# Feed-forward and message stage moved inside the attention loop of a two-layer graph network; norm roots in nine steps

### Which function is being tuned?

```python
h = relu(layernorm(x))
# layer 0: attention over edges, then feed-forward
q, k, v = split(layernorm(h) * ga + ba) @ Wqkv + bqkv       # 8 heads of 32
e = exp(q[src] . k[dst] * SCALE - shift[dst])
agg = segment_sum(v[src] * e, dst) / segment_sum(e, dst)
x1 = h + agg
y  = gelu((layernorm(x1) * gr + br) @ W_in + b_in) @ W_out + b_out   # 256 -> 1024 -> 256
x  = x + x1 + y
# layer 1: messages of 8 relations
h1 = relu(layernorm(x))
h_all = h1 @ W[r]  for r in 0..7                            # (N, 8, 256)
z = gelu(segment_sum(h_all[src, edge_type], dst) + h1 @ loop_w + h_bias + h1)
out = x + layernorm(z) * gamma + beta
```

### What does the change do?

The middle stage's own block is gone. Its work for block m (of the first 22, `TOGETHER`) is done within a pair of attention visits: normalization, the two feed-forward products and GELU in the even visit, statistics of the result and the eight relation products in the odd one. Two visits run first without it; one block goes with the last visit, two come behind the loop. Chunks of five are gone, so the moving side of the first product is 128 columns, not 384 and 256. PSUM is shared anew: one bank for all turned indicators (TURN), one for the sums of every visit (AGG), two for the node block (BX, BY). The last two message evictions, VectorE's before, go to ScalarE. The clearing of `rel` and its stores run inside the loop. The inverse root takes nine steps instead of fourteen and a separate addition of eps; the edge loop uses it too.

```diff
-        def rsqrt(own, var, r, t):                      # plus one step for var + EPS
-            own.did(nc.vector.tensor_scalar(t.bitcast(I32), var.bitcast(I32), 1, None, ALU.logical_shift_right))
-            own.wait()
-            own.did(nc.vector.tensor_scalar(r.bitcast(I32), t.bitcast(I32), -1.0, float(0x5F3759DF), ALU.mult, ALU.add))
-            own.wait()
-            for _ in range(3):
-                own.did(nc.vector.tensor_tensor(t, r, r, ALU.mult))
-                own.wait()
-                own.did(nc.vector.tensor_tensor(t, t, var, ALU.mult))
-                own.wait()
-                own.did(nc.vector.tensor_scalar(t, t, -0.5, 1.5, ALU.mult, ALU.add))
-                own.wait()
-                own.did(nc.vector.tensor_tensor(r, r, t, ALU.mult))
-                own.wait()
+        def root(own, var, h, t, r):
+            own.did(nc.vector.tensor_scalar(h, var, 0.5, 0.5 * EPS, ALU.mult, ALU.add))
+            own.wait()
+            own.did(nc.vector.tensor_scalar(t.bitcast(I32), h.bitcast(I32), 1, None, ALU.logical_shift_right))
+            own.wait()
+            own.did(nc.vector.tensor_scalar(r.bitcast(I32), t.bitcast(I32), -1.0, float(HALF_ROOT), ALU.mult, ALU.add))
+            own.wait()
+            for _ in range(3):
+                own.did(nc.vector.scalar_tensor_tensor(out=t, in0=r, scalar=r, in1=h, op0=ALU.mult, op1=ALU.mult))
+                own.wait()
+                own.did(nc.vector.scalar_tensor_tensor(out=r, in0=t, scalar=1.5, in1=r, op0=ALU.subtract, op1=ALU.mult))
+                own.wait()
...
 # SyncE: visits of a pair, with a block's loads and stores
+                with sp.Fori(0, TOGETHER) as m:
+                    v = 2 * (n0 + m)
+                    sp.wait_ge(att_out, 16 * v + 16)
+                    sp.nop(nofuse=True)
+                    load_block(m)                        # att block -> sums
+                    visit(v, 0)
+                    sp.dma_start(rel[bass.ds(m * P, P), :], zero).then_inc(rel_zeroed, 16)
+                    visit(v + 1, 1)
+                    store_messages(m, 0)                 # one message buffer in the loop
...
 # ScalarE, even visit
+                def visit_hidden(v, u, m):
+                    indices(v + 1, 1 - u)
+                    weights(v, u, 0)
+                    take(v - 1, 1 - u)
+                    y_features(m)
+                    weights(v, u, 1)
+                    weights(v, u, 2)
+                    gelu(m, 0)                           # four of 128x128
+                    gelu(m, 1)
+                    indicators(v + 1, 1 - u)
+                    weights(v, u, 3)
 # ScalarE, odd visit
+                def visit_messages(v, u, m):
+                    indices(v + 1, 1 - u)
+                    weights(v, u, 0)
+                    take(v - 1, 1 - u)
+                    relu(m)
+                    h1_features(m)
+                    weights(v, u, 1)
+                    keep_messages(m, 0)                  # 128x512 from PSUM
+                    weights(v, u, 2)
+                    keep_messages(m, 1)
+                    keep_h1(m)
+                    indicators(v + 1, 1 - u)
+                    keep_messages(m, 2)
+                    weights(v, u, 3)
+                    keep_messages(m, 3)
...
 # TensorE
+                def across(n, v, u, hid=None, out_of=None):
                     pe.wait_ge(indT_ready, v + 3)
                     keys(n, v, u, 0)
+                    turn(v, u)
+                    if hid is not None:
+                        feed(hid)
+                    if out_of is not None:
+                        message(out_of, 2)
                     add_up(v - 1, 1 - u, 2)
                     keys(n, v, u, 1)
                     add_up(v - 1, 1 - u, 3)
+                    if out_of is not None:
+                        message(out_of, 3)
                     carry(v - 1, 1 - u)
...
+                def visit(i, u, hid=None, out_of=None):
                     v = 2 * i + u
+                    if hid is not None:
+                        turn_y(hid)                      # waits for yn_ready
                     keys(i, v, u, 2)
+                    if hid is not None:
+                        hidden(hid, 0)
+                    if out_of is not None:
+                        turn_h1(out_of)                  # waits for h1_ready
+                        message(out_of, 0)
                     add_up(v, u, 0)
                     keys(i, v, u, 3)
+                    if hid is not None:
+                        hidden(hid, 1)
+                    if out_of is not None:
+                        message(out_of, 1)
                     add_up(v, u, 1)
+                    across(i + u, v + 1, 1 - u, hid, out_of)
...
 # VectorE
+                def prepare(m):
+                    dve.wait_ge(sums_in, 16 * m + 16)
+                    h_b = hs[:, bass.ds(m * D, D)]
+                    mid.did(nc.vector.tensor_scalar(rec, sums[:, D:AW], TINY, None, ALU.max))
+                    mid.wait()
+                    mid.did(nc.vector.reciprocal(rec, rec))
+                    mid.wait()
+                    s_h = sums[:, 0:D].rearrange("p (h d) -> p h d", d=DH)
+                    mid.did(nc.vector.tensor_tensor(s_h, s_h, rec.unsqueeze(2).broadcast_to([P, H, DH]), ALU.mult))
+                    mid.wait()
+                    nc.vector.tensor_tensor(h_b, h_b, sums[:, 0:D], ALU.add).then_inc(x1_ready, 1)
+                    dve.wait_ge(x1_ready, m + 2)
+                    dve.nop(nofuse=True)
+                    mid.did(nc.vector.bn_stats(stp, h_b))
+                    mid.wait()
+                    dve.nop(nofuse=True)
+                    mid.did(nc.vector.bn_aggr(mvp, stp))
+                    mid.wait()
+                    root(mid, mvp[:, 1:2], vp, tp, rp)
+                    dve.wait_ge(y_turned, m + 1)
+                    nc.vector.tensor_scalar(yn, h_b, mvp[:, 0:1], rp, ALU.subtract, ALU.mult).then_inc(yn_ready, 1)
+                def statistics(m):
+                    x_b = xs[:, bass.ds(m * D, D)]
+                    dve.wait_ge(ff_psum, m + 1)
+                    dve.wait_ge(x_ready, m + 1)
+                    nc.vector.tensor_tensor(x_b, x_b, ps[:, BY, 0:D], ALU.add).then_inc(ff_taken, 1)
...
+                    root(mid, mvf[:, 1:2], vf, tf, rf)
+                    nc.vector.scalar_tensor_tensor(out=nf, in0=mvf[:, 0:1], scalar=-1.0, in1=rf,
+                                                   op0=ALU.mult, op1=ALU.mult).then_inc(st_ready, 1)
+                def visit(i, u, ahead=None, behind=None):
...
                         if j == 1:
                             to_window(i + u, v + 1, 1 - u)
+                        if j == 0 and ahead is not None:
+                            prepare(ahead)
+                        if j == 0 and behind is not None:
+                            statistics(behind)
+                with dve.Fori(0, TOGETHER) as m:
+                    own.loop(m, 2 * 2 * PAIRS)
+                    mid.loop(m, BLOCK_STEPS)
+                    visit(n0 + m, 0, ahead=m)
+                    visit(n0 + m, 1, behind=m)
```

More of the change, by code:

```diff
@@ L55, in __init__ @@
     def __init__(self, eng, sem):
-        self.eng, self.sem, self.n, self.base = eng, sem, 0, 0
+        self.eng, self.sem, self.n, self.base, self.inside = eng, sem, 0, 0, 0
     def did(self, ins):
         self.n += 1
+        self.inside += 1
         return ins.then_inc(self.sem, 1)
     def loop(self, i, per):
-        self.per, self.first, self.i = per, self.n, i
+        self.per, self.first, self.inside = per, self.n, 0
         self.base = i * per
     def end(self, trips):
-        assert self.n - self.first == self.per, (self.n - self.first, self.per)
+        assert self.inside == self.per, (self.inside, self.per)
         self.base = 0
@@ L582, in program @@
             idx = cut([2, T], I32)
+            sums = cut([AW])
+            yn = cut([D])
+            yT = cut([2, P])
+            gT = cut([FF // 128, P])
+            h1T = cut([2, P])
+            h1s = cut([D])
+            msg = cut([2, R * D])
+            zero = cut([D])
+            rec = cut([H])
+            stp, mvp, vp, tp, rp = cut([6]), cut([2]), cut([1]), cut([1]), cut([1])
+            stf, mvf, vf, tf, rf, nf = cut([6]), cut([2]), cut([1]), cut([1]), cut([1]), cut([1])
             k_ready, k_used = sem("key_rows_ready"), sem("scores_ready")
@@ L762, in _ @@
                 sp.dma_start(att[0:WIN, :], osum[:, 0, :]).then_inc(att_out, 16)
+                for b in range(TOGETHER, NPAD // P):
+                    sp.dma_start(rel[b * P:(b + 1) * P, :], zero).then_inc(rel_zeroed, 16)
                 def visit(v, u):
@@ L767, in visit @@
                     store(v - 1, 1 - u)
-                with sp.Fori(0, nt) as i:
+                n0 = first_of_both(sp)
+                with sp.Fori(0, n0) as i:
                     visit(2 * i, 0)
                     visit(2 * i + 1, 1)
-                visit(2 * nt, 0)
```

(208 more changed lines are left out.)

337 lines of the change are left out of this document (63 added, 274 removed).

### Where does the old version spend its time?

One profiled execution on the slowest core, in us unless ns is written; L12 is line 12 of the kernel. 1 busy time (PEld: TensorE's weight loads), 2 busy tenths in 40 slices (PEclk: granted clock), 3 DMA queues, 4 the chain that ended last, 5 costly groups with the idle time before them and its releaser, 6 DMA issues. The chain is left out here.

```text
span 2009.5 us, 25180 instructions
## 1 busy us (share of the span) xinstructions
PE 1301.5 (65%) x4992; PEld 886.2 (44%) x4992; DVE 971.6 (48%) x3072; ACT 388.0 (19%) x991; POOL 888.0 (44%) x934
## 2 busy tenths in 40 slices
PE   3775676676676666675999999955444555445452
PEld 2333455455454555553565565523233333333331
DVE  6674565555565555555464452423333333333334
ACT  3551221221222222222233233100000000000000
POOL 4604555455455555543112110146566555556550
PEclk9797788888887887887999999976777766677775
DMA  7336666566666666654212112133333333333331
GB/s 168 129 140 215 181 176 188 177 174 187 181 181 186 178 181 184 179 149 144 84 42 83 76 50 83 74 102 104 99 99 102 95 96 94 95 98 99 100 97 34
DMA packets 137435, 256.47 MB, mean 128 GB/s; under 512 B 39798, under 2 KB 86496, under 8 KB 134210
## 3 DMA queue, kind: packets, MB, share of 16 engines
q0 software_dynamic: 50176, 154.19, 26.6%
q1 hardware_dynamic: 87234, 102.02, 15.3%
HBM read 193.49 MB, written 62.65 MB: 127 GB/s over the span
## 5 line engine op out<-in xcount | busy, mean ns | idle before, releaser
L794 POOL DMA_INDIRECT arena<-qv_tab,arena x392 | 392.2, 1001 | 344.2 <-ACT arena L815 211.0
L1396 POOL DMA_INDIRECT arena<-h_all,arena x392 | 374.8, 956 | 286.4 <-DVE arena L1498 173.5
L1465 PE MATMUL ps<-arena 128*128 128x256 f32 x784 | 270.2, 501 | 143.6 <-DMA arena<-h_all,arena 69.4
L898 PE MATMUL ps<-arena 128*128 128x264 f32 x800 | 277.2, 478 | 68.7 <-DVE arena L977 60.2
L887 PE MATMUL ps<-arena 128*128 128x264 bf16 x1188 | 206.5, 319 | 164.3 <-DVE arena L966 144.9
L1465 PEld LDWEIGHTS ps<-arena 128*128 128x128 f32 x784 | 189.6, 253 | 217.6 <-issue 92.7
L989 DVE TENSOR_TENSOR arena<-arena,ps 128x512 f32<-128x512 f32 x196 | 134.3, 685 | 276.4 <-remote 187.2
L887 PEld LDWEIGHTS ps<-arena 128*128 128x128 bf16 x1188 | 152.4, 151 | 235.3 <-DVE arena L966 172.9
L898 PEld LDWEIGHTS ps<-arena 128*128 128x128 f32 x800 | 167.0, 232 | 117.9 <-DVE arena L977 79.9
L1205 PE MATMUL ps<-wrel,arena 128*128 128x512 f32 x400 | 176.7, 595 | 5.4 <-ACT arena L1145 5.4
L977 DVE TENSOR_TENSOR arena<-arena 128x512 f32<-128x512 f32 x197 | 134.9, 685 | 42.8 <-ACT arena L841 42.1
(11 more groups left out here) (172 smaller groups left out, 1528.8 us busy)
## 6 DMA issues: line engine op xcount, KB each, us to landing
h_all<-arena SPq DMA_DIRECT2D x25, 1024.0 KB, 3.9
arena<-dst SPq DMA_DIRECT2D x51, 256.0 KB
arena<-k_tab SPq DMA_DIRECT2D x50, 198.0 KB
att<-arena SPq DMA_DIRECT2D x54, 132.0 KB, 5.0
qv_tab<-arena SPq DMA_DIRECT2D x25, 256.0 KB, 2.1
rel<-arena SPq DMA_DIRECT2D x50, 128.0 KB
arena<-qv_tab,arena POOLq DMA_INDIRECT x392
arena<-h_all,arena POOLq DMA_INDIRECT x392
```

What stands on the lines that cost most here:

```text
L794: pool.indirect_dma_start(out=rowbuf[:, u * T + t, 0:2 * D], out_offset=None, in_=qv_tab, in_offset=bass.IndirectOffsetOnAxis(ap=idx[:, u, ...
L898: last = nc.tensor.matmul(ps[:, 6 + u, 0:AW], ind[:, u, t, :], rowbuf[:, u * T + t, D:2 * D + H], start=(t == 0), stop=False)
L1396: pool.indirect_dma_start(out=rowbuf[:, u * T + t, :], out_offset=None, in_=h_all, in_offset=bass.IndirectOffsetOnAxis(ap=idx[:, u, t:t + ...
L1465: last = nc.tensor.matmul(ps[:, 6 + u, 0:D], ind[:, u, t, :], rowbuf[:, u * T + t, :], start=(t == 0), stop=False)
```

### How fast was the old version?

| engine | busy us | share of the span |
|---|---|---|
| PE (matmul) | 1301.5 | 65% |
| PEld (weight load) | 886.2 | 44% |
| DVE (VectorE) | 971.6 | 48% |
| POOL (GpSimd) | 888.0 | 44% |
| ACT (ScalarE) | 388.0 | 19% |

### What was predicted before the run?

It took no engine as full in the attention loop and TensorE as bounding the middle stage. From 2010 us, merging was to save 113 and the edge loop's root 55, giving 1842; likeliest 1850 us, range 1765 to 1950.

### Did it help?

The edit cost 5.9% of the run time.

The changed kernel takes 2126.9 us (median of 8 runs, 2120.61 to 2134.92) against 2010.87 us before on the same chip: a ratio of 1.0587, 95% interval 1.0565 to 1.0609, or 116 us more. The profiled execution has a span of 2127.4 us (before: 2009.5).

A forecast was written before the change was run, and what follows sets the result against it.

The forecast's parts named there:

- The gather waits are filled: Attention loop merged with middle stage: block work fills VectorE's 4 to 5.6 us and TensorE's 5 us waits per visit.
- VectorE's stops of 4 to 5.6 us: Attention loop before: in each visit VectorE waits 4 to 5.6 us for gathered rows, TensorE 5 us behind it.
- some 36 to 37 us: Merged loop: TensorE's work for a pair of visits (about 20.5 us) and a block (15 us), less if the clock rises.
- The estimate of 40 us for the whole pair: Merged loop: a pair of visits with its block takes 40 us, against 45.7 us before.
- a forecast of 1014: Merged stretch: 4 plain visits (59), 22 pairs (880), last visit with two serial blocks (about 75), 1014 us in all.
- where the prediction put 1127: Same stretch in the kernel before: 49 visits (725 us) and the middle stage's 402 us.
- The term was 55 us for six steps fewer: Edge loop: six root steps fewer save about 2.5 us in each of 25 blocks, some 55 us.
- the prediction's one root: Edge loop before: one root with its eps addition, 15 steps, takes 7.1 us, with late waits of 0.7 us each.
- The strongest way to the other side: Merged loop: short steps at 0.7 us each make a pair 50 us, the kernel about 2060 us; chance of slower 0.11.

### Why was the prediction wrong?

The prediction said 1850 us, from 1765 to 1950, and faster with a chance of 0.87; it came out at 2127, slower by 116.

**The main cause: the merged loop fills none of the waits it was to fill.** The step that failed is "The gather waits are filled". Before, TensorE stood still for 10.2 us of two visits and a block (it was busy 68% of the visits and 95% of the middle stage). Merged, this was to shrink to 3 or 4 us; it grew to 17.2 us a pair (busy 67%). With a block's sums loaded early, which took the pair from 52.3 to 49.0 us, 12.9 are left (busy 74%). With the gathers left out, a pair of plain visits took 17.3 us in place of 29.6, and a merged pair 36.7 in place of 49.0: gathers cost some 12 us either way (the runs without them are from a second chip, 1.4% faster on the kernel before), so merging hides nothing of them. Without gathers there is little left to fill: TensorE's work is 31.9 us of a merged pair and 31.9 of the 34.1 us that two visits (17.3) and a block (16.8) take one after the other. Merged they take 36.7, so that merging by itself cost 2.6 us a pair.

**The wait had been read wrongly.** VectorE's stops of 4 to 5.6 us were taken for waits for gathered rows, which other work could fill. But the rows for the visit that begins at 622.07 us were asked for from 610.36 us on; this is the timeline of the kernel before:

```profile
610.36 0.94 POOL L794 DMA_INDIRECT arena<-qv_tab,arena  x1 [4.12 <-ACT arena L815]
...
611.61 1.25 POOL L794 DMA_INDIRECT arena<-qv_tab,arena  x1 [0.30 <-issue]
...
619.73 0.94 POOL L794 DMA_INDIRECT arena<-qv_tab,arena  x1 [0.30 <-issue]
```

Data of such gathers landed 3 to 4 us after their issue, and the last signals recorded for the first two tiles are of 613.46 and 615.37. What VectorE lacked at 622 was TensorE's signal for the key rows, recorded at 622.05; it came when the burst of eight gathers was over (620.67). In the merged kernel ScalarE waits in the same way for transposes that need no gathered row: about 5 us after their start in 20 of 22 pairs, 0.5 us with the gathers left out. More work for TensorE does not end such a stop: with sums put behind these transposes the signal stayed late (59.4 us in 17 pairs, 65.3 without), and only a part of TensorE's own stop was covered (38.3 us in place of 66.5). With the bytes of each gather cut to an eighth the time stayed (ratio to before 1.0303, and 1.0241 with full rows). The Trainium skill, "Perfetto Trace Analysis", section "DMA Instruction — SWDGE (GPSIMD)", says that the span shown of such an instruction ends when its descriptors are generated and not when the data has moved; the trace agrees, as a gather's span was 0.95 us with short rows and 0.96 with full ones. Why TensorE's signals are late while gathers are issued stays open; the cause need not lie in TensorE, since a small step of SyncE's queue took up to 0.73 us in the kernel before and 0.02 with the gathers left out.

**A wait that the prediction did not see: 66 us.** The load of a block's sums stood in SyncE's queue behind the store of the messages of the block before, which end last in each pair; VectorE's `prepare` waited 8.35 us for it. With the load issued first the kernel took 2061.3 us in place of 2126.9, and a pair 49.0 us in place of 52.3. Most of the 8 us came back as other waits: VectorE's waits for late signals of TensorE, 26.0 us in 18 cases from 300 to 1400 us, became 221.4 us in 39 from 300 to 1300.

**TensorE's work was sized well.** The forecast was "some 36 to 37 us" a pair; TensorE was busy 35.1 us of a pair in the changed kernel and 36.1 with the early load, as it had been 36.0 in two visits and a block before. The estimate of 40 us for the whole pair allowed 3 to 4 us of standing still, and was 9 us short of 49.0 and 12 short of 52.3.

**The sum.** The stretch from the first visit to the edge loop came to 1299 us against a forecast of 1014; it had taken 1149 before, where the prediction put 1127. Against before: 22 pairs at +6.1 us (134 us) and 17 us at the ends, where blocks run one behind the other. Of the 151 us the early load takes back 72 in the trace (66 in the medians).

**The edge loop: mechanism right, term too large.** The term was 55 us for six steps fewer. With the new root alone, in the edge loop of the kernel before, the time fell by 31 us (ratio 0.9848, interval 0.9814 to 0.9882). The chain shrank by more than forecast, a root from 6.3 to 2.1 us on the mean; the 7.1 us of the prediction's one root were above that mean. But a pair of edge visits fell only from 27.1 to 25.6 us (mean of 21, in the changed kernel), as VectorE's steps no longer set it. That the sums and their late signals do so now is read from the trace and not tried: the steps' waits fell from 15.9% to 1.8% of the chain that ended last, and ScalarE waits 296.7 of 500 us, in 20 cases, for signals of the sums.

**The strongest way to the other side** named 50 us a pair, nearly the size, for a reason that did not come true: the short steps of `prepare` and `statistics` cost about 0.2 us each in the merged loop, not 0.7 (in one `prepare` nine steps took from 752.52 to 754.43 us). That 50 is near 52.3 is luck.

Not separated: which hand-overs make up the 2.6 us that merging costs by itself. The trace shows two activation table loads of 1.28 us in each pair, where two visits had one, with VectorE waiting up to 2.3 us behind the second, and TensorE 1.4 us behind `prepare`. Nor is it shown which property of the gathers does the harm, their issuing or their number of rows.

### What carries over to other kernels?

Before moving work into another engine's wait, find the instruction that releases it and check in the timeline that what it is said to wait for was still under way; "remote" names no cause. Leave the suspected cost out in both arrangements: if it costs the same merged and apart, merging does not hide it; look too at which engine is full once it is gone. In an in-order DMA queue put the load that starts the next round ahead of the store that ends this one.

### What did the runs show of the hardware?

While GpSimd issued a burst of eight gathers, some 10 us, TensorE's signals reached VectorE and ScalarE up to 6.5 us late (key rows made by 681.28 us as the profile models it, used at 687.75), and a small step of SyncE's queue up to 0.73 us in place of 0.02; TensorE still issued the matmuls that were ready. A signal early in a burst came at once (products ended at 677.25, signal at 677.26). With gathers left out the same signals took about half a microsecond, and visits of 14.8 us at a granted clock of 0.83 became 8.64 us at 1.00. An eighth of the bytes did not help. In a stop of TensorE of 5.2 us the granted clock fell to 0.50, its lower level, and stayed there for the first 6 us after the stop.

A root of 15 short dependent steps, each with a wait on a count held in a register, took 3.1 to 9.6 us in the edge loop, the longer ones with waits of 0.7 us among the steps; one of nine steps took 2.12 to 2.20 us every time. Behind the loop the long form took 3.09 us, so its steps are not slow by themselves.
